# A graph layer on one core: 18 tiles gathered row by row by the SP queue, and the loads of each block issued from ScalarE

## The chip, the cores and the metric

One Trainium2 chip, and of it one core. The kernel is one launch. The metric is device time in microseconds (us), the median of several runs.

## What is computed

A message-passing layer over a graph of 3125 nodes and 53125 edges. Each node has 160 numbers: 64 scalars and 32 vectors of three components.

```
h = relu(layernorm(x))
s, v = h[:, :64] @ W_nl0, einsum('nmi,mk->nki', h[:, 64:], W_nl1)
rhat = edge_attr / norm(edge_attr);  sh1 = sqrt(3) * rhat
w = relu(edge_feature @ W_fc1) @ W_fc2            # 224 weights of each edge
xs, xv = s[dst], v[dst]                           # a gather of rows
tp = concat(w0*xs, w3*dot(xv, sh1), (w1*xs) x sh1, w2*xv, w4*cross(xv, sh1))
agg = segment_sum(tp, src, num_segments=N) / 32   # a scatter with addition
out = x + gated(agg @ W_out + skip)
```

## The kernel before

**Nodes first.** The nodes are normalized and projected in a first stage of about 35 us. The result is the table `node_table` in HBM, one row of 160 floats for each node. SP's queue writes the table out in six pieces (line 310) and fills the three tables of sums with zeros in between (line 301). Table 0 starts from the skip terms (line 313).

**Edges in groups and blocks.** The edges stand in 416 tiles of 128. Four tiles (`J = 4`) are a group, two groups a block: 104 groups, 52 blocks. What is done with one group runs through four engines in a fixed order, written out by hand in a `step` function for each engine, each group some steps behind the one before:

- GpSimd (POOL) gathers the group's rows with one indirect DMA for each tile (`gathers`, line 388), 7 blocks ahead (`AHEAD`), into a ring of 16 buffers, so it first waits for `prod_ready` of the group 16 earlier.
- VectorE (DVE) multiplies: `cross_products` (L805), `edge_products` (L831 to L834). It also compares the source nodes of a tile with each other (`same_nodes`, L872 and L873, which read `from_row` and `from_col`) so that edges with the same source are summed before they go out, and makes the row numbers of the scatter (`rows_to_add`, L897). Those stand in a ring of 8 groups, so L897 waits until the scatters of the group 8 earlier have landed.
- TensorE (PE) makes the edge weights from the features `ef` (`fc1`, `fc2` L491), transposes the products (L507), multiplies with the output weights (L523) and merges rows of the same source (`merge`, L538).
- ScalarE (ACT) copies what TensorE left: `copy_turned` (L631), `copy_outputs` (L640), `hidden` (L623), and `collect` (L652), which copies two tiles' merged sums into `to_add`.
- POOL scatters: one indirect DMA with addition for each tile (`scatters`, L406). Tile p of a block adds to table `table_of(b, p)`, three tables in turn, and each scatter first waits (`added[t]`) until the last one into the same table has landed. That is the third scatter before it.

The program of POOL is a plain list: the gathers of block b + 7, then the 8 scatters of block b, then the next block.

**What SP does in the loop.** For each block b, SP loads `from_col` and `from_row` of block b + 1 (512 KB for `from_row`, the same 4 KB in each partition), then the features `ef` of block b + 2 (256 KB), then gathers rows one by one. The last tile of a group in slots 7 and 15 of the ring of 16 (`BY_ROW_SLOTS`, from group 15 on: 12 groups) is not gathered by POOL but by SP, with one DMA for each of its 128 rows; 16 node numbers at a time are loaded into SP's registers (L324), then 16 row DMAs follow (L329). `gather_rows(b)` does 32 rows in each block. The loads wait: `load_from(b)` for `idx_ready >= 2b - 2`, the moment at which DVE has done L897 of the last group of block b - 2 and the buffer is free; `load_features(b)` for `fc1_done`.

After the loop the three tables are read back, added, gated and written out; SP waits there for the last scatter.

Of the kernel before, what the change touches and what calls it, by code (L numbers as in the profile page):

```python
# [19 lines left out]
I32 = mybir.dt.int32  # L20

P = 128
# [9 lines left out]
J = 4  # L32
GROUPS = TILES // J
BLOCKS = GROUPS // 2
UNROLL = 4
RING = 8
ROWS_RING = 16
GE = J * P
# [38 lines left out]
BY_DVE = 3  # L77
ZR = 7
ZERO_RUNS = [(a, min(a + ZR, TABLE_ROWS // P)) for a in range(0, TABLE_ROWS // P, ZR)]
BY_ROW_SLOTS = (7, 15)  # L80
BY_ROW_J = J - 1
BY_ROW = [g for g in range(GROUPS) if g % ROWS_RING in BY_ROW_SLOTS and g >= ROWS_RING - 1]
ROWS_PER_BLOCK = P * len(BY_ROW_SLOTS) // (ROWS_RING // 2)
ROWS_PER_LOAD = 16
EARLY_GROUPS = 2
AHEAD = 7
# [1 line left out]
LOOP = RING // 2  # L88
# [53 lines left out]
def valid(k, n):  # L142

    return not isinstance(k, int) or 0 <= k < n


def build_program(nc, x, wpack, edge_t, nodes_to, nodes_from, nodes_row, nodes_by_row, edge_vec, out):
# [3 lines left out]
    with ExitStack() as ctx:  # L151
        def sb(name, shape, dt=F32):
            return ctx.enter_context(nc.sbuf_tensor(name, shape, dt))
# [4 lines left out]
        def sem(name):  # L158
# [19 lines left out]

        ef = sb("ef", [P, 2, GE])
        to_idx = sb("to_idx", [P, TILES], I32)  # L180
        by_row_idx = sb("by_row_idx", [1, len(BY_ROW) * P], I32)
        from_col = sb("from_col", [P, 2, 2 * J], I32)
        from_row = sb("from_row", [P, 2, 2 * GE], I32)
        hid = sb("hid", [P, 2, GE])
# [41 lines left out]
        features_in = [sem(f"features_in{k}") for k in range(2)]  # L226
        from_in = [sem(f"from_in{k}") for k in range(2)]
# [4 lines left out]
        fc1_done, hid_ready, fc2_done, prod_ready = (  # L232
            sem(n) for n in ("fc1_done", "hid_ready", "fc2_done", "prod_ready"))
# [32 lines left out]
        @block.sync  # L266
        def _(sp):
            for c in range(STEPS):
                sp.dma_start(x_sb[:, NODE_STEPS[c], :], x_d[:, NODE_STEPS[c], :]).then_inc(x_in[c], 16)
                if c == 0:  # L270
                    sp.dma_start(w[:, 0:W_FC1], wpack[:, 0:W_FC1]).then_inc(w_in, 16)
                if c == 2:
                    sp.dma_start(vec, edge_vec).then_inc(vec_in, 16)
            sp.dma_start(w[:, W_FC1:W_END], wpack[:, W_FC1:W_END]).then_inc(w_rest_in, 16)
            sp.dma_start(to_idx[:], nodes_to).then_inc(to_in, 16)
            sp.dma_start(by_row_idx[:], nodes_by_row).then_inc(by_row_in, 16)

            def load_features(b, par):

                if valid(b - 2, BLOCKS):  # L280
                    sp.wait_ge(fc1_done, b - 1)
                sp.dma_start(ef[:, par, :], edge_t[:, bass.ds(b * GE, GE)]).then_inc(features_in[par], 16)

            def load_from(b, par):

                if valid(b - 2, BLOCKS):
                    sp.wait_ge(idx_ready, 2 * b - 2)
                sp.dma_start(from_col[:, par, :], nodes_from[:, bass.ds(b * 2 * J, 2 * J)]).then_inc(from_in[par], 16)
                sp.dma_start(from_row[:, par, :],
                             nodes_row[:, bass.ds(b * 2 * GE, 2 * GE)].partition_broadcast(P)  # L290
                             ).then_inc(from_in[par], 16)

            for b in range(2):
                load_features(b, b)
            load_from(0, 0)

            sp.wait_ge(zero_set, 1)
            def clear(t, runs=ZERO_RUNS):

                for a, e in runs:  # L300
                    sp.dma_start(sums[t].rearrange("(p t) m -> p t m", p=P)[:, a:e, :],
                                 zeros[:, 0:e - a, :]).then_inc(zeroed, 16)

            clear(1)
            sp.dma_start(sums[0][NPAD:TABLE_ROWS, :], zeros[:, 0, :]).then_inc(zeroed, 16)

            for c, tt in enumerate(NODE_STEPS):
                sp.wait_ge(rows_ready, tt.stop)
                sp.wait_ge(thirds_ready, c + 1 if c + 1 < STEPS else len(QUADS))
                sp.dma_start(table_d[:, tt, :], node_out[:, tt, NODE_ROWS:NODE_ROWS + F]).then_inc(table_out, 16)  # L310
                clear(2, ZERO_RUNS[c:c + 1])
            for to, at, n in ((0, NODE_SKIP, SO), (SO + V, 0, 2 * V), (SO, NODE_ROWS + F, V)):
                sp.dma_start(sums_d[0][:, :, to:to + n], node_out[:, :, at:at + n]).then_inc(skip_out, 16)
            def gather_rows(b):

                k, r0 = divmod(b * ROWS_PER_BLOCK, P)
                if k >= len(BY_ROW):
                    return
                g = BY_ROW[k]
                u = g % ROWS_RING  # L320
                if r0 == 0 and valid(g - ROWS_RING, GROUPS):
                    sp.wait_ge(prod_ready, 2 * (g - ROWS_RING) + 2)
                for r in range(r0, r0 + ROWS_PER_BLOCK, ROWS_PER_LOAD):
                    _, nodes = nc.values_load_multi_w_load_instructions(  # L324
                        by_row_idx[0:1, k * P + r:k * P + r + ROWS_PER_LOAD], engines=[mybir.EngineType.SP],
                        min_val=0, max_val=NPAD - 1,
                        skip_runtime_bounds_check_because="the reference itself takes these as numbers of nodes")
                    for n, node in enumerate(nodes):
                        sp.dma_start(rows[u][r + n:r + n + 1, BY_ROW_J, SC:CR],  # L329
                                     table[bass.ds(node, 1), :]).then_inc(rows_in[u], 16)  # L330

            sp.wait_ge(by_row_in, 16)
            sp.wait_ge(table_out, 16 * STEPS)
            sp.wait_ge(skip_out, 16 * 3)
            for b in range(BLOCKS):
                if b + 1 < BLOCKS:
                    load_from(b + 1, (b + 1) % 2)
                if b + 2 < BLOCKS:
                    load_features(b + 2, b % 2)
                gather_rows(b)  # L340

            def load_sums(c, j, landed_in):
                n = LAST[c].stop - LAST[c].start
                sp.dma_start(part[c][:, j, 0:n], sums_d[j][:, LAST[c], :]).then_inc(landed_in[c], 16)

            first, second, last = ORDER
            for j in (first, second):
                sp.wait_ge(added[j], 16 * scattered(j, BLOCKS - 1, 2 * J))
                for c in range(BY_DVE):
                    load_sums(c, j, pairs_in)  # L350
            sp.wait_ge(added[last], 16 * scattered(last, BLOCKS - 1, 2 * J))
            for c in range(BY_DVE):
                load_sums(c, last, tables_in)
            for c in range(BY_DVE, len(LAST)):
                for j in ORDER:
                    load_sums(c, j, tables_in)
            for c, tt in enumerate(LAST):
                sp.wait_ge(out_ready, c + 1)
                sp.dma_start(out_d[:, tt, :], out_sb[:, tt, :]).then_inc(stored, 16)
            sp.wait_ge(stored, 16 * len(LAST))  # L360
# [216 lines left out]
        def _(act):  # L577
# [36 lines left out]
            act.wait_ge(sq_ready, 3)  # L614
            nc.scalar.activation(vlen[:, 1, :], vlen[:, 0, :], ACT.Sqrt).then_inc(len_ready, 1)

            def hidden(b, par):
                if not valid(b, BLOCKS):
                    return
                act.wait_ge(fc1_done, b + 1)  # L620
                if valid(b - 2, BLOCKS):
                    act.wait_ge(fc2_done, 4 * b - 4)
                nc.scalar.activation(hid[:, par, :], hid_ps[:], ACT.Relu).then_inc(hid_ready, 1)  # L623

            def copy_turned(g, u, c):
                if not valid(g, GROUPS):
# [29 lines left out]
            def step(i, u):  # L656
                g = RING * i + u
                u1, u2, u3 = (u - 1) % RING, (u - 2) % RING, (u - 3) % RING
                b3 = LOOP * i + (u - 3) // 2
                copy_turned(g - 1, u1, 0)  # L660
                copy_outputs(g - 2, u2, 0)
                copy_turned(g - 1, u1, 1)
                collect(g - 3, u3, 0, b3)
                copy_outputs(g - 2, u2, 1)
                copy_turned(g - 1, u1, 2)
                if u % 2 == 1:
                    hidden(LOOP * i + u // 2 + 1, (u // 2 + 1) % 2)
                collect(g - 3, u3, 1, b3)

            hidden(0, 0)  # L670
            for u in range(RING + SKEW):
                step(0, u)
            with act.Fori(1, GROUPS // RING - 1) as i:
                for u in range(SKEW, RING + SKEW):
                    step(i, u)
            for u in range(SKEW, RING + TAIL - 1):
# [379 lines left out]
```

## Time and profile before

| what | value |
|---|---|
| median of 3 runs | 1385.51 us (1384.33 to 1387.52) |
| the profiled execution's own time | 1384.77 us |
| its span in the trace | 1382.9 us |
| POOL busy | 1066.0 us (77%), 830 instructions |
| PE / DVE / ACT busy | 930.4 / 880.6 / 429.6 us |

The profile shows one execution. Busy time is that of the engine's own instructions; issuing a DMA costs the issuing queue time that isn't in it. For POOL an indirect DMA counts as busy while its descriptors are made; the landing of the data comes later. A chain of waits tells, going back from the end, what released each step. In a timeline, the bracket at the end of a row is the idle time of the engine ahead of it and what ended it.

### The profile page before, as it was taken

To read this page: it belongs to the slowest core of one execution; us is meant where nothing else is said; L and a number is where in the kernel's file an instruction comes from. 1 tells how busy PE (TensorE), PEld (TensorE's weight loads), DVE (VectorE), ACT (ScalarE), POOL (GpSimd) and SP (SyncE) were. 2 spreads that over 40 slices of the span, in tenths; PEclk is the share of its full clock that TensorE was granted. 3 is DMA by queue.
4 is the path that set the end of the run, shared out by engine and by line. 5 is a ranking of instruction groups with operands and counts; after the bars stand their busy time and mean duration, and the time that the engine had idled before them with its cause. 6 is when DMAs were issued, how large, how long until landed. Compare 5 with 4: busy or idle time off the path is not lost.

```text
span 1382.9 us, 26047 instructions
## 1 busy us (share of the span) xinstructions
PE 930.4 (67%) x5648; PEld 793.0 (57%) x5648; DVE 880.6 (64%) x3693; ACT 429.6 (31%) x839; POOL 1066.0 (77%) x830
## 2 busy tenths in 40 slices
PE   7498876757757767577676676776776767769103
PEld 5387765746646656466465565664765656659102
DVE  7899747657566576575675766657647657568105
ACT  5154332323322323223333233232332332325101
POOL 1777788887888888888878888788888887887880
PEclk9699787878777878767778678787787786879656
DMA  9634545455455445454555555545444455445557
GB/s 351 165 94 102 107 79 86 100 80 106 79 80 105 79 83 102 80 105 81 81 105 81 87 98 81 104 81 80 105 78 86 99 79 105 81 78 87 53 53 278
DMA packets 124075, 139.89 MB, mean 101 GB/s; under 512 B 34241, under 2 KB 99585, under 8 KB 123970
## 3 DMA queue, kind: packets, MB, share of 16 engines
q0 software_dynamic: 79296, 74.04, 37.1%
q1 hardware_dynamic: 44674, 64.92, 15.0%
q14 instruction: 97, 0.79, 0.2%
q8 instruction: 8, 0.13, 0.0%
HBM read 86.24 MB, written 52.66 MB: 100 GB/s over the span
## 4 chain that ended last, share of the span: by engine, by line
DMA 31%; DVE 25%; POOL 23%; issue 13%; PE 4%; DVEq 2%; ACT 1%; POOLq 0%; SPq 0%; ACTq 0%
DMA sums<-to_add,add_idx 15%; DMA sums<-spare,add_idx 15%; POOL sums L406 9%; POOL turn_space L388 7%; DVE products_space L805 6%; DVE products_space L834 4%; POOL rows L388 4%; POOL spare L388 3%; DVE before L873 3%; DVE same L872 2%; DVE products_space L832 2%; DVE products_space L831 2%; DVE radial L847 1%; PE o_ps L523 1%; DVE msg L858 1%
## 5 line engine op out<-in xcount | busy, mean ns | idle before, releaser
L507 PE MATMUL t_ps<-w,products_space 128*128 128x128 f32 (+1 forms) x1248 | 226.9, 313 | 339.7 <-DVE products_space L834 339.5
L523 PEld LDWEIGHTS o_ps<-w,pT 128*128 128x128 f32 (+1 forms) x2496 | 369.5, 228 | 40.6 <-issue 38.1
L523 PE MATMUL o_ps<-w,pT 128*128 128x96 f32 (+1 forms) x2496 | 385.0, 314 | 0.0
L406 POOL DMA_INDIRECT sums<-to_add,add_idx x208 | 327.5, 1574 | 66.2 <-issue 46.1
L406 POOL DMA_INDIRECT sums<-spare,add_idx x208 | 326.6, 1570 | 65.0 <-issue 46.1
L507 PEld LDWEIGHTS t_ps<-w,products_space 128*128 128x128 f32 (+1 forms) x1248 | 168.4, 162 | 361.9 <-issue 326.1
L631 ACT ACTIVATE pT<-t_ps 128x512 f32<-128x512 f32 (+1 forms) x312 | 185.3, 594 | 313.9 <-PE t_ps L507 313.4
L897 DVE TENSOR_TENSOR add_idx<-key,from_col 128x4 int32<-128x4 f32 x104 | 17.2, 165 | 364.9 <-DMA sums<-spare,add_idx 202.0
L388 POOL DMA_INDIRECT turn_space<-node_table,to_idx x186 | 186.6, 1003 | 56.7 <-issue 46.3
L640 ACT ACTIVATE msg<-o_ps 128x448 f32<-128x448 f32 x208 | 113.1, 544 | 346.1 <-PE o_ps L523 341.4
L538 PE MATMUL d_ps<-msg,same 128*128 128x192 f32 x832 | 199.2, 369 | 27.0 <-ACT spare L652 13.4
L538 PEld LDWEIGHTS d_ps<-msg,same 128*128 128x128 f32 x832 | 155.7, 219 | 59.2 <-issue 59.1
L491 PE MATMUL w_ps<-w,hid 64*128 64x224 f32 x832 | 145.0, 481 | 0.7 <-ACT hid L623 0.7
L388 POOL DMA_INDIRECT rows<-node_table,to_idx x112 | 113.4, 1013 | 41.3 <-issue 27.1
L873 DVE SCALAR_TENSOR_TENSOR before<-from_row,from_col,w 128x128 f32<-128x128 int32 x416 | 144.4, 347 | 0.0
L388 POOL DMA_INDIRECT spare<-node_table,to_idx x106 | 105.6, 996 | 32.3 <-issue 25.0
L872 DVE TENSOR_SCALAR same<-from_row,from_col 128x128 f32<-128x128 int32 x416 | 127.8, 308 | 0.0
L491 PEld LDWEIGHTS w_ps<-w,hid 64*128 64x128 f32 x832 | 93.6, 244 | 30.9 <-issue 26.2
L847 DVE TENSOR_TENSOR radial<-msg,rhat 128x192 f32<-128x192 f32 x208 | 73.5, 353 | 30.4 <-ACT msg L640 30.2
L652 ACT ACTIVATE spare<-d_ps 128x384 f32<-128x384 f32 x104 | 51.1, 491 | 118.9 <-DMA sums<-spare,add_idx 95.0
L805 DVE TENSOR_TENSOR products_space<-turn_space,rhat 128x256 f32<-128x256 f32 (+2 forms) x240 | 78.7, 393 | 3.5 <-issue 1.3
L652 ACT ACTIVATE to_add<-d_ps 128x384 f32<-128x384 f32 x104 | 51.1, 491 | 73.6 <-DMA sums<-to_add,add_idx 54.1
(96 smaller groups left out, 872.1 us busy)
## 6 DMA issues: line engine op xcount, KB each, us to landing
from_row<-nodes_row SPq DMA_DIRECT2D x52, 512.0 KB
ef<-edge_t SPq DMA_DIRECT2D x52, 256.0 KB
turn_space<-node_table SPq DMA_DIRECT2D x768, 0.6 KB
spare<-node_table SPq DMA_DIRECT2D x768, 0.6 KB
turn_space<-sums SPq DMA_DIRECT2D x9, 480.0 KB, 5.8
sums<-zeros SPq DMA_DIRECT2D x6, 672.0 KB, 9.1
sums<-to_add,add_idx POOLq DMA_INDIRECT x208, 3.5
sums<-spare,add_idx POOLq DMA_INDIRECT x208, 3.5
```

Of the source, the lines that this page charges most:

```text
L388: pool.indirect_dma_start(rows[2 * v + h][:, j, SC:CR], None, table, bass.IndirectOffsetOnAxis(ap=to_idx[:, (2 * b + h) * J + j:(2 * b + h ...
L406: pool.indirect_dma_start(sums[t], bass.IndirectOffsetOnAxis(ap=add_idx[:, 2 * v + h, j:j + 1], axis=0), to_add[2 * v + h][:, j, :], None, ...
L491: ins = nc.tensor.matmul(w_ps[m][:, q * NFC2:(q + 1) * NFC2], hid[half, par, cols], w[half, W_FC2:W_FC2 + NFC2], start=(q == 0), stop=(q = ...
L507: ins = nc.tensor.transpose(t_ps[(3 * u + c) % 2][0:ROWS[c], j * P:(j + 1) * P], prod[:, u % 2, j, a:e], ident)
L523: ins = nc.tensor.matmul(o_ps[m][:, base + oc:base + oc + n], pT[c][u % 2][:, cols], w[0:ROWS[c], wc:wc + n], start=(q == 0 and c == 0), s ...
L538: ins = nc.tensor.matmul(d_ps[:, q * M:(q + 1) * M], same[:, u % 2, 2 * m + q, :], msg[:, u % 2, 2 * m + q, 0:M], start=(q == 0), stop=(q ...
L631: nc.scalar.activation(pT[c][u % 2][:], t_ps[(3 * u + c) % 2][0:ROWS[c], :], ACT.Copy).then_inc(pT_ready, 1)
L640: nc.scalar.activation(msg[:, u % 2, 2 * m:2 * m + 2, :], o_ps[m][:, 0:2 * OUTS].rearrange("p (q o) -> p q o", q=2), ACT.Copy).then_inc(ou ...
L652: nc.scalar.activation(to_add[u][:, 2 * m:2 * m + 2, :], d_ps[:, 0:2 * M].rearrange("p (q o) -> p q o", q=2), ACT.Copy).then_inc(sums_read ...
L805: ins = nc.vector.tensor_tensor(vecs(crs[:, dst, :, i0 * V:(i0 + n) * V], n), vecs(rows[u][:, :, VE + v0 * V:VE + (v0 + n) * V], n), unit( ...
L872: nc.vector.tensor_scalar(same[:, k, j, :], row, col, None, ALU.is_equal)
L873: nc.vector.scalar_tensor_tensor(before[:, j, :], row, col, lower, ALU.is_equal, ALU.mult, accum_out=key[:, 0, k, j:j + 1])
```

## The change

1. `BY_ROW_SLOTS` goes from (7, 15) to (5, 10, 15), and from group 7 on: 18 tiles (of groups 10, 15, 21, 26 and so on to 101) are gathered by SP's row DMAs, 2304 rows in place of 1536. POOL gathers 398 tiles in place of 404.
2. SP no longer loads anything in the loop: it gathers row after row, a whole tile at a time, and waits only for the buffer of the group 16 earlier. Its list of node numbers stands in 18 partitions in place of one.
3. SP loads `ef`, `from_col` and `from_row` of blocks 0 and 1 at the start; before, `from_row` of block 1 was loaded once the table was out.
4. ScalarE issues the loads of all later blocks: `load_from(b)` right behind `collect(2b - 3, 1)`, the copy of the last sums of block b - 2, and then the features of block b + 2. For this ACT's loop is written out in full (a `Fori` before).

```diff
-BY_ROW_SLOTS = (7, 15)
+BY_ROW_SLOTS = (5, 10, 15)
-BY_ROW = [g for g in range(GROUPS) if g % ROWS_RING in BY_ROW_SLOTS and g >= ROWS_RING - 1]
-ROWS_PER_BLOCK = P * len(BY_ROW_SLOTS) // (ROWS_RING // 2)
+BY_ROW = [g for g in range(GROUPS) if g % ROWS_RING in BY_ROW_SLOTS and g >= ROWS_RING // 2 - 1]
...
             for b in range(2):
-                load_features(b, b)
-            load_from(0, 0)
+                sp.dma_start(ef[:, b, :], edge_t[:, b * GE:(b + 1) * GE]).then_inc(features_in[b], 16)
+                sp.dma_start(from_col[:, b, :], nodes_from[:, b * 2 * J:(b + 1) * 2 * J]).then_inc(from_in[b], 16)
+                sp.dma_start(from_row[:, b, :],
+                             nodes_row[:, b * 2 * GE:(b + 1) * 2 * GE].partition_broadcast(P)).then_inc(from_in[b], 16)
...
-            for b in range(BLOCKS):
-                if b + 1 < BLOCKS:
-                    load_from(b + 1, (b + 1) % 2)
-                if b + 2 < BLOCKS:
-                    load_features(b + 2, b % 2)
-                gather_rows(b)
+            for k in range(len(BY_ROW)):
+                gather_rows(k)
...
+            def load_from(b, par):
+
+                if not valid(b, BLOCKS) or b < 2:
+                    return
+                act.wait_ge(idx_ready, 2 * b - 2)
+                act.dma_start(from_col[:, par, :], nodes_from[:, b * 2 * J:(b + 1) * 2 * J]).then_inc(from_in[par], 16)
+                act.dma_start(from_row[:, par, :],
+                              nodes_row[:, b * 2 * GE:(b + 1) * 2 * GE].partition_broadcast(P)).then_inc(from_in[par], 16)
...
                 collect(g - 3, u3, 1, b3)
+                if u % 2 == 0:
+                    load_from(g // 2, g // 2 % 2)
+                    if g >= LOOP:
+                        load_features(g // 2 + 2, g // 2 % 2)
...
-            with act.Fori(1, GROUPS // RING - 1) as i:
+            for i in range(1, GROUPS // RING - 1):
```

On ACT, before, the end of one group's copies and the start of the next (L652 is `collect`, L631 `copy_turned`, L640 `copy_outputs`):

```order
L652 ACTIVATE spare<-d_ps 128x384 [waits summed]
L640 ACTIVATE msg<-o_ps 128x448 [waits summed,out_done]
L631 ACTIVATE pT<-t_ps 128x512 [waits out_done,prod_turned]
L652 ACTIVATE spare<-d_ps 128x384 [waits summed]
L631 ACTIVATE pT<-t_ps 96x512 [waits out_done,prod_turned]
```

The same place of the changed kernel:

```order
L647 ACTIVATE spare<-d_ps 128x384 [waits summed]
L635 ACTIVATE msg<-o_ps 128x448 [waits summed,out_done]
L626 ACTIVATE pT<-t_ps 128x512 [waits out_done,prod_turned]
L647 ACTIVATE spare<-d_ps 128x384 [waits summed]
L616 DMA from_col<-nodes_from 128x8 [waits idx_ready]
L617 DMA from_row<-nodes_row 128x1024
L599 DMA ef<-edge_t 128x512
L626 ACTIVATE pT<-t_ps 96x512 [waits out_done,prod_turned]
```

The three loads of a block now stand behind the second copy of sums, ahead of the next group's first copy.

On SP before, between the rows of two blocks:

```order
L329 DMA turn_space<-node_table 1x160
L288 DMA from_col<-nodes_from 128x8 [waits idx_ready]
L289 DMA from_row<-nodes_row 128x1024
L282 DMA ef<-edge_t 128x512 [waits fc1_done]
L324 TENSOR_LOAD by_row_idx
```

In the changed kernel row follows row, with nothing but the register load of the next 16 numbers between:

```order
L312 DMA turn_space<-node_table 1x160
L307 TENSOR_LOAD by_row_idx
L312 ISA
L312 DMA turn_space<-node_table 1x160
```

At SP's start, the changed kernel has a second set of the three loads ahead of the first zeros:

```order
L278 DMA ef<-edge_t 128x512
L279 DMA from_col<-nodes_from 128x8
L280 DMA from_row<-nodes_row 128x1024
L278 DMA ef<-edge_t 128x512
L279 DMA from_col<-nodes_from 128x8
L280 DMA from_row<-nodes_row 128x1024
L287 DMA sums<-zeros 128x1344 x3
```

Before, the two `ef` stood there with one `from_col` and one `from_row`; the other pair came behind the skip terms (L313).

## Rows read from the trace of the kernel before

**Rows 1.** The page, part 1: busy time of each engine, share, instructions.

```profile
PE 930.4 (67%) x5648; PEld 793.0 (57%) x5648; DVE 880.6 (64%) x3693; ACT 429.6 (31%) x839; POOL 1066.0 (77%) x830
```

**Rows 2.** Waits: engine, line, what ended it; total us, times, longest us.

```profile
POOL sums L406 <- issue: 92.2, 302, 0.3
POOL sums L406 <- ACT to_add L652: 2.7, 4, 1.8
DVE add_idx L897 <- DMA sums<-spare,add_idx: 202.0, 25, 9.6
```

**Rows 3.** The page, part 5: costliest groups, POOL's; busy us, mean ns of one.

```profile
L406 POOL DMA_INDIRECT sums<-to_add,add_idx x208 | 327.5, 1574 | 66.2 <-issue 46.1
L388 POOL DMA_INDIRECT turn_space<-node_table,to_idx x186 | 186.6, 1003 | 56.7 <-issue 46.3
```

**Rows 4.** Windows up to 616.8 us, of L652 (ACT), then L406 (POOL), with their counts.

```profile
0.00:616.80 616.80, 46.18 (x94) 0.81 0.53 109
0.00:616.80 616.80, 251.74 (x160) 0.81 0.53 109
```

**Rows 5.** Timeline of POOL, its first gather: start us, us, what, [idle before it].

```profile
36.14 1.15 POOL L388 DMA_INDIRECT rows<-node_table,to_idx  x1 [7.46 <-DMA node_table<-spare]
```

**Rows 6.** Timeline of SP's queue, last stores of the table; windows (clock, DMA share, GB/s).

```profile
29.20 2.37 SPq L310 DMA_DIRECT2D node_table<-spare  x2
...
30.00:36.00 6.00, 2.22 (x12) 0.98 (x11) 5.61 (x28) 1.36 (x3) 0.00 (x0) 0.99 0.99 301
```

**Rows 7.** Timeline of SP's queue, 32 rows; and the register load's ns min/median/max.

```profile
619.92 15.04 SPq L329 DMA_DIRECT2D turn_space<-node_table  x32
...
L324 SPq TENSOR_LOAD <-by_row_idx x96: 1138/1221/1602, 48.5 to 1204.9; - x96
```

**Rows 8.** Timeline, all engines, one block of the loop.

```profile
617.63 0.43 SPq L289 DMA_DIRECT2D from_row<-nodes_row  x1
...
623.87 1.61 POOL L406 DMA_INDIRECT sums<-to_add,add_idx  x1 [0.30 <-issue]
...
625.09 0.49 ACT L652 ACTIVATE spare<-d_ps 128x384 f32<-128x384 f32 x1 [0.19 <-PE d_ps L538]
```

**Rows 9.** The chain that ended last: start us, us from issue to landing, what.

```profile
125.69 6.52 DMA sums<-to_add,add_idx
...
625.79 3.56 DMA sums<-to_add,add_idx
...
1244.78 5.85 DMA sums<-to_add,add_idx
...
1260.78 6.75 DMA sums<-spare,add_idx
```

**Rows 10.** Timeline of SP's queue near those three scatters.

```profile
126.02 0.46 SPq L289 DMA_DIRECT2D from_row<-nodes_row  x1
...
1245.45 0.43 SPq L289 DMA_DIRECT2D from_row<-nodes_row  x1
...
1261.99 0.43 SPq L289 DMA_DIRECT2D from_row<-nodes_row  x1
```

**Rows 11.** Timeline of POOL, the third scatter after each of those three.

```profile
132.94 1.56 POOL L406 DMA_INDIRECT sums<-to_add,add_idx  x1 [1.79 <-ACT to_add L652]
...
1251.39 1.66 POOL L406 DMA_INDIRECT sums<-to_add,add_idx  x1 [1.03 <-DMA sums<-to_add,add_idx]
...
1268.28 1.63 POOL L406 DMA_INDIRECT sums<-spare,add_idx  x1 [1.86 <-DMA sums<-spare,add_idx]
```

**Rows 12.** Timeline, first and last of 44 blocks: second copy of sums, scatter nearest it.

```profile
146.87 1.77 POOL L406 DMA_INDIRECT sums<-to_add,add_idx  x1 [0.31 <-issue]
...
147.46 0.49 ACT L652 ACTIVATE to_add<-d_ps 128x384 f32<-128x384 f32 x1 [0.19 <-PE d_ps L538]
...
1228.91 0.49 ACT L652 ACTIVATE spare<-d_ps 128x384 f32<-128x384 f32 x1 [0.19 <-PE d_ps L538]
...
1229.30 1.59 POOL L406 DMA_INDIRECT sums<-to_add,add_idx  x1 [0.30 <-issue]
```

More of the change, by code:

```diff
@@ L180, in build_program @@
         to_idx = sb("to_idx", [P, TILES], I32)
-        by_row_idx = sb("by_row_idx", [1, len(BY_ROW) * P], I32)
+        by_row_idx = sb("by_row_idx", [len(BY_ROW), P], I32)
         from_col = sb("from_col", [P, 2, 2 * J], I32)
@@ L276, in _ @@
             sp.dma_start(by_row_idx[:], nodes_by_row).then_inc(by_row_in, 16)
[L278 to L291, printed above, removed]
             for b in range(2):
-                load_features(b, b)
-            load_from(0, 0)
+                sp.dma_start(ef[:, b, :], edge_t[:, b * GE:(b + 1) * GE]).then_inc(features_in[b], 16)
+                sp.dma_start(from_col[:, b, :], nodes_from[:, b * 2 * J:(b + 1) * 2 * J]).then_inc(from_in[b], 16)
+                sp.dma_start(from_row[:, b, :],
+                             nodes_row[:, b * 2 * GE:(b + 1) * 2 * GE].partition_broadcast(P)).then_inc(from_in[b], 16)
             sp.wait_ge(zero_set, 1)
@@ L313, in _, with gather_rows @@
                 sp.dma_start(sums_d[0][:, :, to:to + n], node_out[:, :, at:at + n]).then_inc(skip_out, 16)
[L314 to L318, printed above, removed]
+            def gather_rows(k):
                 g = BY_ROW[k]
                 u = g % ROWS_RING
-                if r0 == 0 and valid(g - ROWS_RING, GROUPS):
+                if valid(g - ROWS_RING, GROUPS):
                     sp.wait_ge(prod_ready, 2 * (g - ROWS_RING) + 2)
-                for r in range(r0, r0 + ROWS_PER_BLOCK, ROWS_PER_LOAD):
+                for r in range(0, P, ROWS_PER_LOAD):
                     _, nodes = nc.values_load_multi_w_load_instructions(
-                        by_row_idx[0:1, k * P + r:k * P + r + ROWS_PER_LOAD], engines=[mybir.EngineType.SP],
+                        by_row_idx[k:k + 1, r:r + ROWS_PER_LOAD], engines=[mybir.EngineType.SP],
                         min_val=0, max_val=NPAD - 1,
@@ L615, in _, with load_features @@
             nc.scalar.activation(vlen[:, 1, :], vlen[:, 0, :], ACT.Sqrt).then_inc(len_ready, 1)
+            def load_features(b, par):
+                if valid(b, BLOCKS):
+                    act.dma_start(ef[:, par, :], edge_t[:, b * GE:(b + 1) * GE]).then_inc(features_in[par], 16)
             def hidden(b, par):
@@ L623, in hidden @@
                 nc.scalar.activation(hid[:, par, :], hid_ps[:], ACT.Relu).then_inc(hid_ready, 1)
+                if b + 2 < LOOP:
+                    load_features(b + 2, par)
+            def load_from(b, par):
[5 more added lines that the diff above has]
+                              nodes_row[:, b * 2 * GE:(b + 1) * 2 * GE].partition_broadcast(P)).then_inc(from_in[par], 16)
             def copy_turned(g, u, c):
@@ L1045 @@
         "nodes_row": np.ascontiguousarray(in_blocks(src).reshape(1, TILES * P)),
-        "nodes_by_row": np.ascontiguousarray(in_blocks(dst)[[g * J + BY_ROW_J for g in BY_ROW], :, 0].reshape(1, -1)),
+        "nodes_by_row": np.ascontiguousarray(in_blocks(dst)[[g * J + BY_ROW_J for g in BY_ROW], :, 0]),
         "edge_vec": np.ascontiguousarray(in_blocks(ea).transpose(1, 0, 2)),
```

## The prediction, made before the changed kernel was run

> **What bounds the kernel now.** I read the busy times first. POOL leads with 1066.0 us, 77% of the span [rows 1], and the next view, the waits, says what its other time is: pauses of 0.3 us between two indirect DMAs, put down to "issue", 302 of them ahead of scatters, the longest 0.3 us [rows 2]; the 186 gathers of the costliest kind have 56.7 us of such idle time ahead of them, 0.305 us each [rows 3]. So 0.3 us belongs to every gather and scatter, as part of its price, and POOL is in truth never idle in the loop. The costliest groups give the prices: 1.574 us for a scatter and 1.003 us for a gather [rows 3]; with the pause, 1.88 and 1.31 us. 416 scatters and 404 gathers are then 1310 us, nearly the whole span, and 12.6 us for each of the 104 groups.
>
> The other engines run ahead and wait for POOL. DVE waits 202.0 us in L897 for scatters to land [rows 2]. Up to 616.8 us ACT has made 94 copies of sums, 47 groups, and POOL has begun 160 scatters, 40 groups [rows 4]. Seven groups, some 88 us, lie between. Whatever makes DVE, PE or ACT later by less than that costs nothing. What makes POOL issue less, or wait, moves the end one for one. So I priced the change on POOL alone, and looked for waits of POOL.
>
> **Part 1: six gathers leave POOL.** 404 gathers become 398; each of the six takes 1.003 + 0.305 us with it: -7.85 us, all of it on the path.
>
> **Part 2: SP's rows.** 32 rows take 15.04 us with one register load within, and the other load adds 1.22 us [rows 7]: 16.3 us for 32 rows, 65 us for a tile. Three tiles in 16 groups are 195 us of SP, against 16 x 12.6 = 202 us, so SP keeps up barely. Its 18 tiles are 1175 us; from about 49 us on they end near 1224 us, well ahead of the end of the loop. Tiles that come late, as the first ones may, stop DVE, and that is covered by the 88 us. I take 0. If that cover were gone, each tile that is late would cost its lateness.
>
> **Part 3: the start.** POOL's first gather waits until the table is out [rows 5]. SP's queue is full there: two stores of the table take 2.37 us to issue, where a load elsewhere takes 0.43 [rows 8], and in the window around them the DMA share is 0.99 at 301 GB/s [rows 6]. Now 512 KB of `from_row` and 4 KB of `from_col` stand ahead of them in the same queue. At 301 GB/s that is 1.7 us, all of it on the path to the first gather. I take +1.7 us; the lower end is 0, if the last store has slack in the queue.
>
> **Part 4: the loads move to ACT, and to another time.** ACT pays about 0.4 us to issue each, 1.3 us in a block, at 31% busy [rows 1]: covered. It doesn't wait either: SP's load waited for the same row numbers and was issued at 617.63 us [rows 8], 7 us ahead of ACT's copy. That is the point. Before, SP issued the 512 KB as soon as the buffer was free, at 617.63 us in the block shown, six us ahead of the block's first scatter, while POOL gathered [rows 8]. ACT now issues it behind its copy, which ends at 625.09 + 0.49 = 625.58 us, between two scatters [rows 8].
>
> What a load does to a scatter in flight, this trace shows three times, near the start and the end of the loop, where phases differ. Scatters begun 0.33, 0.67 and 1.21 us before such a load was issued [rows 10] took 6.52, 5.85 and 6.75 us to land, where one left alone takes 3.56 [rows 9]. Three scatters later comes the next one into the same table, 5.6 us after. It has to wait: 1.79, 1.03 and 1.86 us of idle, 0.3 of which is the usual pause, so 1.49, 0.73 and 1.56 us lost, 1.26 in the mean [rows 11]. (The first of the three is put down to ACT's copy, also in the waits [rows 2]; that copy had been made long before, and the landing at 132.21 us fits.) The gathers pay nothing for a load, as nobody waits for them soon.
>
> How often will it happen? In 44 blocks, from the copy that ended at 147.95 us to the one at 1229.40 us [rows 12], I set the end of the second copy against POOL's scatters. The `from_row` would be issued some 0.4 us after it. In 39 of the 44 a scatter begins between 1.1 us before and 0.8 us after the copy's end, as at -1.08 us in the first and -0.10 us in the last of them. In the other 5 the run of scatters begins 1.9 us or more after. This relation holds under the change too, since both hang on the scatters of the block before: POOL goes from them through its gathers to the next run, and DVE, PE and ACT from their landing to the copy. ACT loads 50 blocks, 47 after the first scatter: 47 x 39 / 44 = 42 hits. At 1.26 us each that is +52.6 us. The three waits that the kernel has already, 3.8 us, are among the loads that move: -3.8. Bounds: 36 hits at 0.73 are 26 us, 47 at 1.56 are 73 us.
>
> **How a rule weighs here.** The rows show a scatter delayed by 2.3 to 3.2 us, about as long as the whole load could take. The Trainium skill (DMA: Bandwidth & Descriptors, section on queues, rings and completion order) says that each DMA engine takes turns between the queues that have work for it, a packet at a time. By that rule ACT's load in a queue of its own would only share turns with the scatter; the time that this gives is that of the third rival.
>
> **The sum.** The profiled execution took 1384.8 us, 0.7 below the median of the runs, within their spread. 1384.8 - 7.85 + 1.7 + 52.6 - 3.8 = 1427 us. With the bounds the likeliest case goes from 1400 to 1448 us.
>
> **Rivals.**
> *The load meets no scatter that counts.* One mechanism, on the other side: ACT's issue reaches the engines early or late enough that the scatter is landed, or the next into the same table isn't due. Then POOL keeps only what it gains: 1384.8 - 7.85 + 1.7 = 1379 us, and 1375 if the three present waits go too. For it: 44 loads in the middle of the trace cost nothing now. Against it: they run beside gathers, and the three beside scatters all cost. It decides at a landing of about 4.9 us: 5.6 less the 0.7 that POOL needs after a landing.
> *SP falls behind.* At 70 us a tile it would end at 49 + 1260 = 1309 us, and the last groups would come when POOL wants them; up to 10 us on top of the rest. For it: three tiles fill SP almost wholly. Against it: the cover of 88 us.
> *The scatter only shares.* If the load takes turns with it, I price a hit at half the smallest of the three, 0.36 us: 42 x 0.36 = 15 us, and 1384.8 - 7.85 + 1.7 + 15 - 3.8 = 1390 us. Against it: SP's loads had a queue other than the scatter's too, and cost what they cost.
> *The change doesn't do what it says.* If six gathers fewer only give POOL six pauses, with the waits elsewhere, the time stays at 1385. The missing waits of POOL speak against that.
>
> **Chances.** The forecast 0.57; no hit 0.20; sharing only 0.13; SP behind 0.05; nothing moves 0.05. Below 0.2% a measurement of this kernel can't tell a change from none. Faster is the no-hit case and a little of sharing: 0.22. Slower is the forecast, most of sharing, and SP: 0.71. The rest, 0.07, is the same. The range takes in the no-hit case and the top of the forecast: 1375 to 1448 us; the likeliest case's own range is 1400 to 1448.
>
> **What would show it.** In the changed kernel's waits, POOL ahead of L385 (the scatters) should have some 40 waits for a DMA of sums, each 1.0 to 1.9 us, 50 us together. The chain should show scatters of 6 us once in a block, where the `from_row` of ACT's queue is issued within 1.2 us after their start. POOL should have 398 gathers, its first at 37.8 us. If those waits are missing and POOL's pauses are still 0.3 us, part 4 is wrong and the time is 1379. If scatters land late but POOL doesn't wait, the cost of a hit is mis-sized. Waits of DVE for rows of SP should be there, with no effect on POOL.

## The result: slower by 1.4%, less than half of what was forecast

The changed kernel takes 1405.0 us (median of 8 runs, 1400.71 to 1410.44), the kernel before 1385.7 us beside it (1384.29 to 1387.52): a ratio of 1.0142, 95% interval 1.0123 to 1.0161. Forecast were 1427 us, +42; it became +19. The sign and the mechanism were right and the size was not. The profiled execution took 1403.31 us, its span is 1401.5.

The page's busy times (engine, busy us, share, instructions) and three of its costliest groups, of the changed kernel:

```profile
PE 925.8 (66%) x5648; PEld 782.7 (56%) x5648; DVE 880.1 (63%) x3693; ACT 429.8 (31%) x839; POOL 1063.1 (76%) x824
...
L385 POOL DMA_INDIRECT sums<-to_add,add_idx x208 | 328.8, 1581 | 75.6 <-issue 49.4
L385 POOL DMA_INDIRECT sums<-spare,add_idx x208 | 327.8, 1576 | 76.4 <-issue 48.0
...
L367 POOL DMA_INDIRECT turn_space<-node_table,to_idx x180 | 180.9, 1005 | 54.9 <-issue 47.0
```

Against [rows 1] and [rows 3]: POOL has its six instructions fewer, and the prices of a gather and a scatter hardly moved. What moved is the idle time in front of the scatters, 75.6 us where 66.2 stood, and 76.4 for the other 208, which the page of the kernel before has with 65.0:

```profile
L406 POOL DMA_INDIRECT sums<-spare,add_idx x208 | 326.6, 1570 | 65.0 <-issue 46.1
```

The waits of the changed kernel (what waited, for what: total us, times, longest):

```profile
POOL sums L385 <- issue: 97.4, 319, 0.4
...
POOL sums L385 <- DMA sums<-spare,add_idx: 22.8, 46, 1.7
...
POOL sums L385 <- DMA sums<-to_add,add_idx: 20.1, 41, 1.3
...
POOL sums L385 <- ACT to_add L647: 6.7, 7, 2.1
...
POOL sums L385 <- ACT spare L647: 5.0, 3, 1.9
```

The waits for the landing of an earlier scatter now reach 1.7 us. Those put down to ACT's copies are of the same kind: in this trace each copy that a scatter needs had ended 46 us or more before the scatter began, as ACT runs some seven groups ahead, as in [rows 4]. The chain that ended last (start, us from issue to landing, what) names the scatters that land late, here five of them:

```profile
250.96 6.13 DMA sums<-to_add,add_idx
275.74 6.18 DMA sums<-spare,add_idx
...
581.46 6.59 DMA sums<-spare,add_idx
606.90 6.20 DMA sums<-spare,add_idx
632.97 6.00 DMA sums<-to_add,add_idx
```

[Rows 9] had 3.56 us in the middle of the loop. Around the scatter at 606.90, POOL's and ACT's timelines of the changed kernel:

```profile
606.90 1.62 POOL L385 DMA_INDIRECT sums<-spare,add_idx  x1 [0.30 <-issue]
608.82 1.60 POOL L385 DMA_INDIRECT sums<-spare,add_idx  x1 [0.30 <-issue]
610.72 1.57 POOL L385 DMA_INDIRECT sums<-spare,add_idx  x1 [0.30 <-issue]
613.36 1.56 POOL L385 DMA_INDIRECT sums<-spare,add_idx  x1 [1.07 <-DMA sums<-spare,add_idx]
...
607.02 0.49 ACT L647 ACTIVATE spare<-d_ps 128x384 f32<-128x384 f32 x1
607.03 0.33 ACTq L616 DMA_DIRECT2D from_col<-nodes_from  x1
607.40 0.45 ACTq L617 DMA_DIRECT2D from_row<-nodes_row  x1
607.88 0.45 ACTq L599 DMA_DIRECT2D ef<-edge_t  x1
608.43 0.59 ACT L626 ACTIVATE pT<-t_ps 96x512 f32<-96x512 f32 x1 [0.92 <-issue]
```

This is part 4 of the prediction, step by step: the load is issued 0.50 us after the scatter at 606.90, that scatter lands at 613.10, and the third one after it, into the same table, begins at 613.36 after 1.07 us of idle. It also shows two details that the prediction had otherwise. ACT's queue issues the load while the copy in front of it still runs: `from_row` goes out at 607.40, 0.11 us ahead of the copy's end at 607.51, not 0.4 us behind it. And the scatter that waited begins 0.26 us after the landing, where the prediction had added 0.7 us.

The DMA queues of the same trace show where the delay arises. q10 carries ACT's loads, q0 POOL's gathers and scatters, q1 SP's rows; a line gives packets, MB and the share of the 16 DMA engines' time. From 608.25 to 610.75 us, all queues that had packets:

```profile
q10 hardware_dynamic: 154, 0.52, 87.7%
q1 hardware_dynamic: 2, 0.00, 0.1%
```

And from there to 612.25 us, the two largest:

```profile
q0 software_dynamic: 176, 0.13, 58.1%
q10 hardware_dynamic: 147, 0.27, 50.4%
```

For 2.5 us, in which two thirds of the 768 KB start, no packet of POOL's queue does; then both go side by side. What keeps POOL's packets back in the first part was not tried.

For this and every kernel below I counted, on POOL's timeline, the pauses ahead of its gathers and scatters that are over 0.4 us, less the usual 0.305 us each. A scatter counts as hit when a `from_row` is issued up to 1.2 us behind its start, between 140 and 1240 us of the trace, so without the loop's two ends; its landing is the last increment that it gives its table's semaphore, and it makes POOL wait when the pause ahead of the next scatter into the same table is over 0.4 us. A scatter with no load near it lands 3.5 to 3.6 us after its start in the median.

| kernel | median us | ratio to before (95%) | waits over 0.4 us | their sum us | first gather at us | hit scatters: number, those that make POOL wait, median landing us |
|---|---|---|---|---|---|---|
| before | 1385.7 | | 4 | 4.4 | 36.14 | 0 |
| changed | 1405.0 | 1.0142 (1.0123 to 1.0161) | 31 | 24.9 | 38.43 | 20, 20, 6.1 |
| load in gathers | 1377.8 | 0.9943 (0.9923 to 0.9962) | 4 | 4.1 | 38.56 | 0 |
| and the start | 1376.2 | 0.9936 (0.9914 to 0.9958) | 3 | 2.1 | 36.64 | 1, 1, 5.8 |
| two slots | 1407.0 | 1.0154 (1.0128 to 1.0181) | 28 | 24.3 | 37.96 | 19, 19, 6.2 |
| load later | 1429.0 | 1.0320 (1.0275 to 1.0364) | 43 | 45.7 | 38.28 | 25, 25, 6.3 |
| small features | 1378.6 | 0.9952 (0.9931 to 0.9972) | 6 | 2.2 | 37.72 | 20, 2, 5.1 |
| 0.6 us later | 1412.6 | 1.0213 (1.0181 to 1.0245) | 30 | 28.6 | 38.31 | 22, 21, 6.2 |
| gathers, two slots | 1385.0 | 1.0011 (0.9997 to 1.0025) | 3 | 2.5 | 37.76 | 0 |
| features apart | 1381.9 | 0.9964 (0.9947 to 0.9981) | 13 | 6.6 | 38.20 | 24, 7, 5.2 |
| half a MB more | 1460.8 | 1.0520 (1.0464 to 1.0576) | 51 | 84.8 | 38.16 | 14, 14, 7.6 |

The counts are of one profiled execution each, the medians of all. The kernels were timed in four sittings, in which the kernel before took 1385.7 us (beside the change), 1386.6 (beside load in gathers, and the start, two slots and load later), 1383.7 (beside small features, 0.6 us later and gathers, two slots) and 1386.2 (beside the last two); across sittings the ratios compare better than the medians. Of the two spans, 18.6 us apart: waits 24.9 - 4.4 = +20.6; six gathers -7.85; first gather +2.3; scatters 6 ns longer in the mean, 416 of them, +2.5; the remaining 1 us is in the gathers and the tail.

### The profile page after: what moved, and what is told of

It is laid out like the page before. It is cut to its first block, busy times and chain, and to the rows that moved or that the text cites. A ratio compares the mean times of both kernels' runs of the same rounds, so it can differ in the third digit from the quotient of the medians.

```text
span 1401.5 us, 27688 instructions
## 1 busy us (share of the span) xinstructions
PE 925.8 (66%) x5648; PEld 782.7 (56%) x5648; DVE 880.1 (63%) x3693; ACT 429.8 (31%) x839; POOL 1063.1 (76%) x824
## 3 DMA queue, kind: packets, MB, share of 16 engines
q14 instruction: 125, 1.02, 0.2%
## 4 chain that ended last, share of the span: by engine, by line
DMA 34%; POOL 31%; issue 15%; DVE 15%; PE 3%; DVEq 1%; ACT 1%; POOLq 0%; SPq 0%; ACTq 0%
DMA sums<-to_add,add_idx 17%; DMA sums<-spare,add_idx 16%; POOL sums L385 10%; POOL turn_space L367 9%; POOL rows L367 6%; POOL spare L367 5%; DVE products_space L804 4%; DVE products_space L833 3%; DVE before L872 1%; DVE same L871 1%; DVE products_space L831 1%; DVE products_space L830 1%; DVE radial L846 1%; DMA spare<-sums 1%; DVE msg L857 1%
## 5 line engine op out<-in xcount | busy, mean ns | idle before, releaser
L502 PEld LDWEIGHTS o_ps<-w,pT 128*128 128x128 f32 (+1 forms) x2496 | 364.3, 226 | 40.3 <-issue 38.4
L385 POOL DMA_INDIRECT sums<-to_add,add_idx x208 | 328.8, 1581 | 75.6 <-issue 49.4
L385 POOL DMA_INDIRECT sums<-spare,add_idx x208 | 327.8, 1576 | 76.4 <-issue 48.0
L502 PE MATMUL o_ps<-w,pT 128*128 128x96 f32 (+1 forms) x2496 | 380.8, 312 | 0.0
L367 POOL DMA_INDIRECT turn_space<-node_table,to_idx x180 | 180.9, 1005 | 54.9 <-issue 47.0
L517 PE MATMUL d_ps<-msg,same 128*128 128x192 f32 x832 | 192.7, 359 | 43.7 <-ACT spare L647 20.5
L517 PEld LDWEIGHTS d_ps<-msg,same 128*128 128x128 f32 x832 | 149.1, 213 | 81.4 <-issue 81.4
L804 DVE TENSOR_TENSOR products_space<-turn_space,rhat 128x256 f32<-128x256 f32 (+2 forms) x240 | 78.6, 394 | 18.6 <-issue 14.3
```

What stands on the lines that cost most here:

```text
L367: pool.indirect_dma_start(rows[2 * v + h][:, j, SC:CR], None, table, bass.IndirectOffsetOnAxis(ap=to_idx[:, (2 * b + h) * J + j:(2 * b + h ...
L385: pool.indirect_dma_start(sums[t], bass.IndirectOffsetOnAxis(ap=add_idx[:, 2 * v + h, j:j + 1], axis=0), to_add[2 * v + h][:, j, :], None, ...
L502: ins = nc.tensor.matmul(o_ps[m][:, base + oc:base + oc + n], pT[c][u % 2][:, cols], w[0:ROWS[c], wc:wc + n], start=(q == 0 and c == 0), s ...
L517: ins = nc.tensor.matmul(d_ps[:, q * M:(q + 1) * M], same[:, u % 2, 2 * m + q, :], msg[:, u % 2, 2 * m + q, 0:M], start=(q == 0), stop=(q ...
L804: ins = nc.vector.tensor_tensor(vecs(crs[:, dst, :, i0 * V:(i0 + n) * V], n), vecs(rows[u][:, :, VE + v0 * V:VE + (v0 + n) * V], n), unit( ...
```

## The experiments

**The loads back beside the gathers.** The loads are issued behind ACT's first copy of the step in place of its last:

```diff
                 copy_turned(g - 1, u1, 0)
+                if u % 2 == 0:
+                    load_from(g // 2, g // 2 % 2)
+                    if g >= LOOP:
+                        load_features(g // 2 + 2, g // 2 % 2)
...
                 collect(g - 3, u3, 1, b3)
-                if u % 2 == 0:
...
```

> The changed kernel with one thing moved: ScalarE issues the three loads of a block some 8 us earlier, behind its first copy of turned products of the step (it then waits for the row numbers), so that the 512 KB fall into POOL's gathers as in the kernel before. Theory (a load issued just after a scatter's start delays its landing to about 6 us and POOL waits at the third scatter after it): POOL's pauses over 0.4 us fall from 28 to 5 or fewer, and the time is 1385.7 - 7.9 for the six gathers + 2.3 for the later first gather - 4 for the waits that the kernel before had = 1376, in any case 1374 to 1382 us. Rival (what cost the time is the issue of loads on ScalarE, or SP's denser rows, wherever the loads fall): 1398 to 1408 us.

Measured: 1377.8 us and 4 waits. Timelines of this kernel, ACT's queue and POOL, show the load in its new place:

```profile
616.30 0.45 ACTq L617 DMA_DIRECT2D from_row<-nodes_row  x1
...
616.11 1.12 POOL L367 DMA_INDIRECT spare<-node_table,to_idx  x1 [0.31 <-issue]
617.53 0.95 POOL L367 DMA_INDIRECT spare<-node_table,to_idx  x1 [0.30 <-issue]
...
623.78 1.61 POOL L385 DMA_INDIRECT sums<-to_add,add_idx  x1 [0.30 <-issue]
```

The load goes out 7.5 us ahead of the run of scatters, and every pause in this stretch is 0.30 us. The same bytes on the same queue of the same engine, and SP's 18 tiles as in the change: all of the slowdown hung on where the load stands in POOL's order. That ScalarE issues it shows no cost in the time.

**And the start.** On top of the first, block 1's `from_col` and `from_row` go back behind the skip terms:

```diff
+            first_from(0)
...
+            first_from(1)
             for k in range(len(BY_ROW)):
                 gather_rows(k)
```

> The same as the first, and from_row and from_col of block 1 are loaded by SP behind the skip terms again, ahead of its rows. Theory (512 KB more ahead of the table's last store make the first gather 2.3 us later): first gather back at 36.1 us from 38.4, time 2.3 us under the first kernel, 1374. Rival (the later first gather is covered or has another cause): the same time as the first, within 1 us.

Measured: 1376.2 us, the first gather at 36.64 us. The first gathers of the changed kernel and of this one:

```profile
38.43 1.15 POOL L367 DMA_INDIRECT rows<-node_table,to_idx  x1 [7.88 <-DMA node_table<-spare]
```

```profile
36.64 1.15 POOL L372 DMA_INDIRECT rows<-node_table,to_idx  x1 [8.37 <-DMA node_table<-spare]
```

The first gather comes 1.9 us earlier than in the first experiment, and the median is 1.6 us lower. The two intervals overlap, so the time doesn't settle what the start is worth; the first gather shows only that it comes earlier. In the nine kernels that load both blocks ahead of the table it stands at 37.72 to 38.56 us. This kernel has the lowest median of the study, 0.6% under the one before.

**Two slots.** The change with slots 7 and 15 of before:

```diff
-BY_ROW_SLOTS = (5, 10, 15)
+BY_ROW_SLOTS = (7, 15)
...
-BY_ROW = [g for g in range(GROUPS) if g % ROWS_RING in BY_ROW_SLOTS and g >= ROWS_RING // 2 - 1]
+BY_ROW = [g for g in range(GROUPS) if g % ROWS_RING in BY_ROW_SLOTS and g >= ROWS_RING - 1]
```

> The changed kernel with the slots of the kernel before, 7 and 15: 12 tiles by SP, 404 gathers on POOL, loads on ScalarE as in the change. Theory (POOL is the bound, each gather costs 1.31 us): 1405 + 7.9 = 1413 us, 1408 to 1418 with the number of scatters that happen to be hit. Rival (SP's denser rows delay the scatters): faster than the changed kernel, 1390 to 1403 us.

Measured: 1407.0 us, just under the range of the theory and above that of the rival. With some 30 hits that fall as they may, 2 us against the changed kernel can't price six gathers. The pair without hits can:

**Gathers, two slots.** The first experiment with the same two slots.

> The first kernel of the loads in POOL's gathers, with the slots of the kernel before, 7 and 15. It differs from the first kernel in the six gathers and SP's denser rows alone. Theory (POOL bound, 1.31 us a gather, SP's rows free): 1378 + 7.9 = 1386 us, 1384 to 1388, no change against the kernel before but for the start. Rival (SP's 18 tiles cost something that hides part of the gain): 1388 us or more.

Measured: 1385.0 us against 1377.8 with 18 tiles: 7.1 us for six gathers, against 7.85 worked out from the rows. The two come from different sittings, and against the kernel before beside each (1.0011 and 0.9943) they are 9.4 us apart, give or take some 3 us. Both agree with 7.85; the theory's 1386 holds.

**Load later.** The loads stand some 3 us later in ACT's order, inside POOL's run:

```diff
                 copy_outputs(g - 2, u2, 0)
+                if u % 2 == 1 and g > 0:
+                    load_from(g // 2, g // 2 % 2)
+                    if g > LOOP:
+                        load_features(g // 2 + 2, g // 2 % 2)
...
                 collect(g - 3, u3, 1, b3)
-                if u % 2 == 0:
...
```

> The changed kernel with ScalarE's loads some 3 us later, behind the first copy of outputs of the next step, where POOL's run of scatters is under way in nearly every block. Theory: in place of 29 of 47 loads nearly all meet a scatter begun 0 to 1.6 us before: 40 waits of POOL or more, of 0.9 us, 36 us in all against 25, so 1412 to 1425 us. Rival (the number of waits does not hang on where in POOL's run the load is issued): 25 to 32 waits and 1400 to 1410 us.

Measured: 1429.0 us and 43 waits, 45.7 us. The waits of this kernel:

```profile
POOL sums L385 <- DMA sums<-spare,add_idx: 30.5, 47, 1.8
...
POOL sums L385 <- DMA sums<-to_add,add_idx: 23.3, 37, 1.6
POOL sums L385 <- ACT to_add L647: 15.0, 13, 2.4
POOL sums L385 <- ACT spare L647: 9.0, 8, 2.3
```

In a block of the loop POOL's run began at 617.02 us and `from_row` was issued at 620.80 by ACT's timeline. So 43 waits are what comes when nearly every load falls into the run of scatters. The time passes the theory's range by 4 us: each wait is 1.06 us, not 0.9.

**0.6 us later.** The loads behind the next step's first copy, at about the time the prediction had assumed:

```diff
                 copy_turned(g - 1, u1, 0)
+                if u % 2 == 1 and g > 0:
...
```

> The changed kernel with the loads behind the next copy of turned products, 0.6 us later, where from_row is issued about 0.45 us after the end of the copy of sums, as the prediction had assumed, and not 0.12 us ahead of it. Corrected theory (only a scatter begun 0.1 to 1.8 us before the issue is late enough to count, at 0.85 us each): 30 to 36 waits, 1404 to 1412 us. The prediction's own count (also scatters begun up to 0.4 us after the issue, at 1.26 us each): 42 waits, 53 us of them, 1422 to 1432 us.

Measured: `from_row` goes out 0.32 us behind the end of the copy of sums in the median, and there are 30 waits of 0.95 us, 28.6 us in the profiled execution (1407.89 us, the lowest of four; the median, 1412.6, is 0.6 us over the corrected theory's range). Both the count and the sum are the corrected theory's; the prediction's 42 and 53 are not reached.

**Small features.** Only the bytes change: the features of later blocks are loaded into one partition, and the rest of them is left out.

```diff
-act.dma_start(ef[:, par, :], edge_t[:, b * GE:(b + 1) * GE]).then_inc(features_in[par], 16)
+act.dma_start(ef[0:1, par, :], edge_t[0:1, b * GE:(b + 1) * GE]).then_inc(features_in[par], 16)
```

> The changed kernel, but the features of blocks 2 to 51 are loaded into one partition alone (2 KB in place of 256 KB), so the edge weights of those blocks are computed from features of blocks 0 and 1; all instructions stay. Theory (the 512 KB of from_row, issued first, are what the scatter in flight waits behind): 22 to 32 waits of POOL over 0.4 us as in the changed kernel, 1399 to 1406 us. Rival (all 768 KB count, landing is late in proportion): landing 5.2 us at most, under 10 waits, 1380 to 1392 us.

My theory fell here. 1378.6 us and 6 waits: 512 KB alone in the same place cost next to nothing. The landings of scatters say why. The profile's own lines, this kernel first, then the changed one, cover only 108 and 154 of the 416 scatters:

```profile
DMA to landing us min/median/max: 3.4/3.5/5.6
```

```profile
DMA to landing us min/median/max: 3.4/3.6/6.7
```

By the semaphore's increments all can be read: the 20 hit scatters here land after 5.1 us in the median (6.3 the latest), before the third scatter after them is due, and 2 make POOL wait; in the changed kernel it is 6.1 us, and all 20 do. I formed another theory, that lateness is in proportion to all bytes of the load, and put it to two tests.

**Features apart.** All is loaded; the features are issued in the gathers, `from_row` where the change has it.

```diff
                 copy_turned(g - 1, u1, 0)
+                if u % 2 == 0 and g >= LOOP:
+                    load_features(g // 2 + 2, g // 2 % 2)
...
                 if u % 2 == 0:
                     load_from(g // 2, g // 2 % 2)
-                    if g >= LOOP:
-                        load_features(g // 2 + 2, g // 2 % 2)
```

> The changed kernel with from_col and from_row issued where the change has them, and the features alone issued earlier, behind the first copy of turned products, beside POOL's gathers. Nothing is left out. New theory (a scatter in flight lands late in proportion to all the bytes of the load: 1.6 us for 512 KB, 2.5 us for 768 KB, and only landing over about 5.4 us makes POOL wait): under 10 waits, 3 us in all, 1376 to 1384 us. Rival (the run before was fast for another reason, such as DMAs of one partition): 25 waits or more, 1398 to 1408 us.

Measured: 1381.9 us. 13 waits are more than expected, but of 0.5 us each, and the time is in the theory's range. Of 24 hit scatters, which land after 5.2 us in the median, 7 make POOL wait. The profile's line, again for 108 scatters:

```profile
DMA to landing us min/median/max: 3.4/3.5/5.4
```

**Half a MB more.** `from_row` is loaded twice in the change's place, the second time into a buffer of its own that nobody reads:

```diff
...
+                act.wait_ge(extra_in, 16 * (b - 2))
+                act.dma_start(extra[:],
+                              nodes_row[:, b * 2 * GE:(b + 1) * 2 * GE].partition_broadcast(P)).then_inc(extra_in, 16)
...
```

> The changed kernel with 512 KB more in the same place: from_row is loaded a second time into a buffer that nobody reads, between from_row and the features. New theory (in proportion to the bytes): the landing of scatters that are hit grows by another 1.6 us to 7.5 to 8 us, and scatters begun up to 1.5 us after the issue count too, so 40 waits or more of 2 us or more, over 80 us in all, 1455 to 1500 us. Rival (a scatter only waits for what is ahead of it in the engines, at most the first half of a load): about 30 waits of 0.9 us, 1403 to 1412 us.

Measured: 1460.8 us, 51 waits, 84.8 us. The total and the time are those of the theory; a single wait is 1.66 us, short of the 2 expected.

```profile
POOL sums L388 <- DMA sums<-spare,add_idx: 47.9, 49, 3.2
POOL sums L388 <- DMA sums<-to_add,add_idx: 41.6, 48, 3.2
...
DMA to landing us min/median/max: 3.4/3.6/8.8
```

Hit scatters thus land after 5.1 and 5.2 us beside 512 KB, 6.1 to 6.3 beside 768 and 7.6 beside 1280, in the median: 1.5 to 1.6, 2.6 to 2.8 and 4.0 us over the 3.55 of one left alone, or 1.5 to 1.9 us for each 512 KB at all three sizes. By the 301 GB/s of [rows 6] 512 KB would take 1.7 us, an estimate. That is why the features mattered: they carry a scatter that is late for nothing over the edge at which POOL waits. The Trainium skill's rule of turns between queues, a packet at a time (DMA: Bandwidth & Descriptors, section on queues, rings and completion order), had given the rival in which a scatter shares and pays little. A scatter here is late by most of what stands in the load, so for the sum the measurement decides, not that rival. In the load followed above, turns between ACT's queue and POOL's show only in its later part, where both go side by side from 610.75 us on.

## Why the prediction was right and wrong

**Right: what bounds the kernel, and the way it goes wrong.** POOL's pauses set the end. Six gathers gave 7.1 us by the medians of the pair without hits and 9.4 by their ratios, where 7.85 was forecast. The load that moves into POOL's scatters cost more than that: 1405.0 us in the change, 1377.8 with the load beside the gathers and all else as in the change.

**Right: SP's rows.** SP's register loads in the changed kernel (times in ns min/median/max, first and last start in us):

```profile
L307 SPq TENSOR_LOAD <-by_row_idx x144: 1179/1251/1657, 49.6 to 1196.0; - x144
```

144 of them from 49.6 to 1196.0 us are 8.0 us for 16 rows, 64 us a tile; the prediction had 65 and an end near 1224. The rows cost nothing that the times show.

**Small: the start.** +2.3 us in place of +1.7, the first gather at 38.43 in place of the 37.8 predicted. The nine kernels with this start have it at 37.72 to 38.56 us, so the forecast lies within their spread.

**Wrong: "42 hits. At 1.26 us each that is +52.6 us."** It was 31 waits and 24.9 us: 0.80 us each. This term of the sum alone is 27.7 us too large, more than all of the miss of 22, and the 24.9 lie below its own lower bound of 26. That the time still fell into the likeliest case's 1400 to 1448 us is luck: 1384.8 us with the six gathers, the later first gather and the waits as measured makes 1399.9, and the profiled execution's 1403.3 comes from 3.5 us, in the scatters, the gathers and the tail, that the sum left out. Three parts of the term were off.

- *The window of a hit.* The prediction counted scatters begun from 1.1 us before to 0.8 us after the copy's end, which is as wide as the scatters are apart, so that nearly each block had one. The three rows it could see were begun 0.33 to 1.21 us before the issue; the rest of the window was assumed. In the changed kernel 37 of the 47 loads still have a scatter in that window, but only 28 have a wait (two of these have a second one; the 31st wait, at 1263.54 us, has no load near it, like one of 0.58 us at 1242.92 in the kernel before). Of the other 19 loads 17 are those in which the run of scatters begins at the copy's end or later, and two fall into the last, long run. The first scatter of such a run begins behind the load's issue; it lands late too, but within some 5.5 us, and that costs next to nothing.
- *The point at which POOL waits.* It was set at 4.9 us, with 0.7 us after a landing. Of the 31 scatters that waited, 22 began 0.27 or 0.39 us after the landing, as the one above, which puts their edge nearer 5.4 us. The other nine, which wait for ACT's sums as well, took 0.76 to 1.14 us; the three that the prediction went by were all of that kind.
- *The price of one.* The mean of three, 1.26 us, was taken from the two ends of the loop. Over the whole changed kernel it was 0.80: 0.72 for those 22 scatters, 1.02 for the nine.

When the load was issued 3 us later, so that hardly any could miss, the time became 1429.0 us, near the 1427 forecast. That is luck in part, as the waits came to 45.7 us, not 52.6, and each scatter was 17 ns longer than before, 7 us for all 416. Still, the forecast priced a kernel in which each load hits, and the change lies at the edge of POOL's run, where two in three do. That the issue came 0.5 us earlier than assumed is the smaller part: put near where the prediction had it, there were 30 waits, not 42.

**What stays open.** [Rows 9] and [rows 10] have a scatter that landed after 6.75 us beside a `from_row` with no features behind it, near the end of the loop. In the two kernels with 512 KB in the scatters' way the hit scatters reach 6.3 and 5.8 us at most. From 1264.5 us to its landing a third queue, `q8 instruction`, moves 0.02 MB beside it in the kernel before; whether that made it later wasn't tried. Nor was what keeps POOL's packets back while the first two thirds of a load go out. That the runs of the changed kernel spread over 10 us, where the runs of before beside them spread over 3, fits a number of hits that differs from run to run; it was argued, not shown.

## What to carry to other kernels

Before moving a load, ask what is in flight at its new moment, and whether anybody waits for that soon: here the same bytes cost nothing beside gathers that are needed much later, and 25 us beside scatters that are waited for three issues on. A late transfer costs only what it is late beyond its slack, so take the edge from the trace and count the cases on each side of it, and don't widen the window beyond what the cases seen have shown. Price such a cost with an upper case (all hit) and a lower one (half do), and keep the forecast between the two unless rows decide.

## What the runs showed that I had not expected

256 KB of features behind 512 KB decide most of what a collision costs: 1405.0 us with them, 1381.9 without, at the same place of `from_row`. And ACT's queue issued its DMA at 607.03 us, 0.01 us after its own copy began: a DMA behind an activation in the program didn't wait for the activation's end.
